# A macaron block on eight cores: Q first in the projections, the two tokens' pass moved from pair 16 to pair 48, and the last gate pass begun beside the last out-projection

## What was changed

- Projections: Q's weights are fetched in four quarters with a semaphore each instead of one transfer. Each tile does its four chunks of Q first, then K, then V; before it was K, Q, V. The first tile waits for each quarter, and for `wkv` only ahead of its fifth chunk. ScalarE moves its emptying of the turned Q and K behind V's chunk, and V's store is issued earlier in the order of its queue.
- Start of the attention: the first group of keys, queries and values is issued ahead of the small vectors, and the first loads of the pass of the two tokens are issued right after it. The pass starts at pair 48 instead of 16, and ends inside the pairs.
- End of the attention: the engines arrive at `phase` before the last 16 chunks of out-projection. GpSimd then issues the three small rows, and after that the gate's weights, one quarter as each column is done. The spreading of the two tokens' rows, the statistics and transposes of the first tiles run between the chunks. Tiles of the last pass are laid over buffers that are free by then, and the pass has its own PSUM banks (`px4`, `pg4`).
- Last gate pass: ScalarE normalises tile n+2 behind the four chunks of tile n; before, it normalised tile n+1 ahead of them.

The diff, cut to its core (the rest hands `sg4[sl]`, `x4[n % 6]` and the banks around under their new names, and moves both `project_out` functions out of `attend`, with `d_wb` waited to 16 instead of 32):

```diff
-CHAIN_FROM = 16
+CHAIN_FROM = 48
...
-            th1 = thought_space("1", sb3, NW[1])
+            encT = sb3("encT", [128, 2, NH, 512], BF16)
             xa = sb3("xa", [128, 2, D])
-            encT = sb3("encT", [128, 2, NH, 512], BF16)
...
+            th1 = thought_space("1", sb3, NW[1])
...
+            x4a = sb4("x4a", [128, 2, D])
+            u4 = sb4("u4", [128, 2, D])
+            x4b = sb4("x4b", [128, 2, D])
+            x4c = sb4("x4c", [128, 1, D])
+            sg4b = sb4("sg4b", [128, 2, D], BF16)
...
-            x4 = sb4("x4", [128, 6, D])
+            x4d = sb4("x4d", [128, 1, D])
...
-            sg4 = sb4("sg4", [128, 4, D], BF16)
-            u4 = sb4("u4", [128, 2, D])
+            sg4a = sb4("sg4a", [128, 2, D], BF16)
...
+                def store_v(m):
+                    s, it = divmod(m, TT)
+                    if m % 4 == 3:
+                        e.wait_ge(a_pj, 6 * m + 6)
+                        e.dma_start(vd[s, :, :, it - 3:it + 1, :].rearrange("k p i d -> p k (i d)"),
+                                    vq[:, :, :, :].rearrange("p k i d -> p k (i d)")).then_inc(d_vs, 16)
...
-                        e.wait_ge(a_pj, 6 * m + 6)
-                        e.dma_start(vd[s, :, :, it - 3:it + 1, :].rearrange("k p i d -> p k (i d)"),
-                                    vq[:, :, :, :].rearrange("p k i d -> p k (i d)")).then_inc(d_vs, 16)
...
+                        store_v(n - 1)
...
-                def store_piece(q):
-                    c, t = divmod(q, 4)
-                    e.wait_ge(v_op, 4 * (NT - 4) + q + 1)
-                    e.dma_start(rows_of(xs2, tile_at(NT - 4 + t))[:, c * 512:(c + 1) * 512], piece(q)).then_inc(
-                        d_to, 16)
-
+                load_group(0)
+                chain = thought(1)
+                next(chain)
                 e.wait_ge(g_zero, 4)
                 load_last(1, xs1)
                 load_norm(1, ("ing", "inb"))
-                load_group(0)
                 load_x(0)
                 load_x(1)
-                chain = thought(1)
                 for J in range(NJ):
                     g, i = divmod(J, 32)
...
+                for _ in chain:
+                    pass
+                arrive(e)
                 for q in range(16):
                     load_piece(q)
+
...
+                def store_piece(q):
+                    c, t = divmod(q, 4)
+                    e.wait_ge(v_op, 4 * (NT - 4) + q + 1)
+                    e.dma_start(rows_of(xs2, tile_at(NT - 4 + t))[:, c * 512:(c + 1) * 512], piece(q)).then_inc(
+                        d_to, 16)
+
+                def load(n):
+                    sl = n % 6
+                    if n == 3:
+                        e.wait_ge(d_to, 256)
+                    if n >= 6:
+                        e.wait_ge(d_y[sl], 16 * (n // 6))
+                    e.dma_start(x4[sl], rows_of(xs2, n)).then_inc(d_x4[sl], 16)
...
+                for n in range(3):
+                    load(n)
                 for q in range(16):
                     store_piece(q)
-                    for _ in range(8):
-                        next(chain, None)
-                for _ in chain:
-                    pass
-                e.wait_ge(d_to, 256)
...
-            end_phase(e, 3)
-            ffn2_last()
+            e.wait_ge(phase, 15)
+            last_out_and_ffn2()
...
-                e.dma_start(wbig[:, :, :], qkv_[:, :, :]).then_inc(d_wb, 16)
+                for c in range(4):
+                    e.dma_start(wbig[:, :, c * 512:(c + 1) * 512],
+                                qkv_[:, :, c * 512:(c + 1) * 512]).then_inc(d_gw[c], 16)
...
 
-                ln_in(0)
-                ln_in(1)
+                for c in range(4):
+                    if c == 3:
+                        ln_in(0)
+                        ln_in(1)
+                    e.wait_ge(p_op, 4 * (NT - 4) + 4 * c + 4)
+                    e.dma_start(wbig[:, :, c * 512:(c + 1) * 512],
+                                gwv[:, :, c * 512:(c + 1) * 512]).then_inc(d_w4[c], 16)
                 for n in range(NT + 1):
...
                 next(chain, None)
-            for q in range(16):
-                if q % 4 == 3:
-                    c = q // 4
-                    e.wait_ge(p_op, 4 * (NT - 4) + q + 1)
-                    e.dma_start(wbig[:, :, c * 512:(c + 1) * 512],
-                                gwv[:, :, c * 512:(c + 1) * 512]).then_inc(d_w4[c], 16)
-                for _ in range(8):
-                    next(chain, None)
             for _ in chain:
                 pass
...
-                    col = D if i == 0 else (i - 1) * 512
+                    col = i * 512
...
-                    if n:
-                        empty_qk(n - 1)
...
                         e.activation(vq[:, :, n % 4, :], pj[c % 4][:, :].rearrange("p (k d) -> p k d", d=HD),
                                      AF.Identity).then_inc(a_pj, 1)
+                    if n:
+                        empty_qk(n - 1)
...
                 for n in range(NT + 1):
-                    if n + 1 < NT:
-                        normalise(n + 1)
                     if n < NT:
                         for c in range(4):
                             q = n * 4 + c
                             e.wait_ge(p_g4, q + 1)
+                            if c == 0 and n == 2:
+                                e.wait_ge(d_to, 256)
                             if c == 0 and n >= 4:
                                 e.wait_ge(v_y, n - 3)
-                            e.activation(sg4[:, n % 4, c * 512:(c + 1) * 512], pg[q % 4][:, :], AF.Tanh,
+                            e.activation(sg4[n % 4][:, c * 512:(c + 1) * 512], pg4[q % 4][:, :], AF.Tanh,
                                          scale=0.5).then_inc(a_th4, 1)
+                    if n + 2 < NT:
+                        normalise(n + 2)
                     if n:
                         out_norm(n - 1)
...
             attend()
-            end_phase(e, 3)
+            arrive(e)
+            e.wait_ge(phase, 15)
...
-                build_bsel(bsel4)
-                in_stats(0)
-                in_stats(1)
-                spread(1, bcB4)
-                halve_out(1, gOB4, bOB4)
-                empty_x(0)
+                    seq(e.tensor_tensor(sg4[sl], sg4[sl], gOB4[:, :], ALU.mult))
...
+                rows = spread(1, bcB4)
+                for i in range(16):
+                    project_out(NU - 16 + i)
+                    if i == 1:
+                        e.wait_ge(phase, 15)
+                        build_bsel(bsel4)
+                    elif 2 <= i < 10:
+                        next(rows)
+                    elif i == 10:
+                        next(rows, None)
+                        in_stats(0)
+                    elif i == 11:
+                        in_stats(1)
+                    elif i == 12:
+                        halve_out(1, gOB4, bOB4)
+                    elif i == 14:
+                        empty_x(0)
...
                         e.wait_ge(v_last, 4)
-                        e.wait_ge(d_wb, 32)
...
+                    if n == 0 and i < 4:
+                        e.wait_ge(d_gw[i], 32)
+                    elif n == 0 and i == 4:
+                        e.wait_ge(d_wkv, 32)
                     for kt in range(KT):
-                        if i == 0:
-                            wt = wkv[:, kt, 0:KVW]
-                        elif i == 5:
-                            wt = wkv[:, kt, KVW:2 * KVW]
+                        if i < 4:
+                            wt = wbig[:, kt, i * 512:(i + 1) * 512]
                         else:
-                            wt = wbig[:, kt, (i - 1) * 512:i * 512]
+                            wt = wkv[:, kt, (i - 4) * KVW:(i - 3) * KVW]
...
                 turn_x(0)
-                e.wait_ge(d_wkv, 32)
-                e.wait_ge(d_wb, 16)
...
                     chunk(n, 3)
                     chunk(n, 4)
+                    chunk(n, 5)
                     if n:
                         turn_qk(n - 1)
-                    chunk(n, 5)
                 turn_qk(NT - 1)
...
-                for i in range(NU - NH, NU):
-                    for j in range(8):
-                        project_out(i, j)
-                        next(chain, None)
                 for _ in chain:
                     pass
...
-                spread(1, bsel4)
-                turn_x(0)
+                rows = spread(1, bsel4)
+                for i in range(16):
+                    for j in range(8):
+                        project_out(NU - NH + i, j)
+                    if i == 1:
+                        e.wait_ge(phase, 15)
+                    elif 2 <= i < 10:
+                        next(rows)
+                    elif i == 14:
+                        turn_x(0)
                 e.wait_ge(d_gb, 32)
                 for n in range(NT):
                     e.wait_ge(v_x4, 2 * n + 2)
                     for c in range(4):
```

(97 more changed lines are left out.)

43 lines of the change are left out of this document (15 added, 28 removed).

## The program it belongs to

```python
x = x + 0.5 * ffn(layernorm(x))
x = x + attn(layernorm(x))
x = x + 0.5 * ffn(layernorm(x))

def ffn(x):                       # D = 2048, H = 8192
    thought = layer_norm(x)[:, -1, :] @ agg_w + agg_b      # the last token of each sequence
    for _ in range(4):
        t = gelu(layer_norm(thought) @ d1_w + d1_b)
        thought = thought + (t @ d2_w + d2_b)
    broadcast = (thought @ bc_w + bc_b)[:, None, :]
    gate = sigmoid(x @ gate_w + gate_b)                    # every token
    return layer_norm(x + gate * broadcast)

def attn(x):
    q, k, v = rms_norm(x @ wq), rms_norm(x @ wk), x @ wv   # 16, 4 and 4 heads, rotary on q and k
    return softmax(q k^T / sqrt(128)) v @ wo
```

## The kernel as it stood

| | |
|---|---|
| time, median of 3 runs | 4904.33 us (lowest 4901.67) |
| profiled execution: its own time | 4912.8 us |
| profiled execution: span of the slowest core | 4911.7 us (eight cores: 4874.0 to 4911.7) |
| TensorE matmul busy | 3746.8 us, 76% |
| VectorE busy | 2829.1 us, 58% |
| ScalarE busy | 2160.2 us, 44% |
| mean granted TensorE clock, that core | 0.877 of full speed |
| DMA | 1098.40 MB, mean 224 GB/s |

### One profiled run, no edit

How to read it: one execution, slowest core, us unless ns; L and a number is a source line. 1 busy time by engine, 2 the same in 40 slices (tenths; PEclk the granted TensorE clock), 3 DMA queues, 4 the chain that set the end, 5 groups by cost and what they waited for, 6 DMA issues and landing times.

```text
span 4911.7 us, 68880 instructions; the slowest of 8 cores (4874.0 to 4911.7 us)
## 1 busy us (share of the span) xinstructions
PE 3746.8 (76%) x20569; PEld 1586.0 (32%) x20937; DVE 2829.1 (58%) x3465; ACT 2160.2 (44%) x3286; POOL 420.1 (9%) x880
## 2 busy tenths in 40 slices
PE   1377787843432989889758999999999999588887
PEld 0133333311100444444322333333333333243333
DVE  2122222200005777787458778788787777278877
ACT  1123332200001444444457777777777777033332
POOL 1000000000001111111100000000000000022322
PEclk7698788875555999999889999999999999799998
DMA  9999999999999356564375776786686683822232
GB/s 281 243 321 329 329 320 331 329 335 328 328 270 189 119 153 153 159 154 148 95 197 178 245 278 245 257 293 246 247 297 220 250 302 103 176 86 103 108 115 86
DMA packets 210659, 1098.40 MB, mean 224 GB/s; under 512 B 18936, under 2 KB 64048, under 8 KB 101760
## 3 DMA queue, kind: packets, MB, share of 16 engines
q1 hardware_dynamic: 177024, 995.33, 58.4%
q0 software_dynamic: 28672, 65.08, 9.2%
q10 hardware_dynamic: 4608, 33.56, 2.0%
HBM read 949.26 MB, written 226.49 MB: 239 GB/s over the span
## 4 chain that ended last, share of the span: by engine, by line
PE 39%; DMA 26%; DVE 16%; issue 6%; ACT 5%; POOL 3%; another core or an unknown queue 2%; SPq 1%; DVEq 0%; ACTq 0%; POOLq 0%
PE pS L1949 9%; PE pM L1981 8%; PE pO L1963 7%; PE pg L1849 7%; DMA stg<-d2w 6%; DMA stg<-d1w 5%; PE pA L1821 4%; DVE bst L1455 4%; DMA sgd<-sg 2%; DMA win<-d1bf 2%; DMA stgb<-d2bf 2%; DMA win<-d2bf 2%; ACT pP L1273 2%; PE pj L1919 2%
## 5 line engine op out<-in xcount | busy, mean ns | idle before, releaser
L1273 ACT ACTIVATE pP<-pS 128x512 bf16<-128x512 f32 x2048 | 1094.9, 594 | 378.7 <-PE pS L1949 308.1
L1620 DVE TENSOR_TENSOR acc<-acc,pP 128x1024 f32<-128x1024 f32 x768 | 939.5, 1223 | 226.2 <-ACT pP L1273 195.8
L1949 PE MATMUL pS<-qr,kr 128*128 128x512 bf16 x2048 | 649.5, 388 | 101.0 <-ACT pP L1273 77.9
L1981 PE MATMUL pM<-wbig,encT 128*128 128x512 bf16 x1999 | 586.6, 383 | 15.3 <-DVE encT L1634 11.8
L1963 PE MATMUL pO<-pP,vr 128*128 128x512 bf16 x1924 | 592.4, 385 | 6.7 <-ACT pP L1273 1.1
L1849 PE MATMUL pg<-wbig,xfm 128*128 128x512 bf16 x1982 | 506.1, 411 | 52.4 <-DMA wbig<-gw 41.1
L1849 PE MATMUL pg<-wbig,xf 128*128 128x512 bf16 x2000 | 470.9, 390 | 26.7 <-DVE xf L1680 20.1
L1919 PE MATMUL pj<-wbig,xf 128*128 128x512 bf16 x2000 | 448.7, 380 | 2.5
L1383 DVE CAST win<-stg 128x2048 bf16<-128x2048 f32 x72 | 88.9, 1236 | 483.2 <-DMA stg<-d2w 203.7
L1116 ACT ACTIVATE win<-stg 128x2048 bf16<-128x2048 f32 x72 | 137.4, 1909 | 428.8 <-DMA stg<-d2w 198.6
L1949 PEld LDWEIGHTS pS<-qr,kr 128*128 128x128 bf16 x2048 | 180.7, 99 | 449.1 <-issue 307.3
(11 more groups left out here) (188 smaller groups left out, 3948.3 us busy)
## 6 DMA issues: line engine op xcount, KB each, us to landing
win<-d1bf SPq DMA_DIRECT2D x192, 1024.0 KB, 8.8
win<-d2bf SPq DMA_DIRECT2D x164, 1024.0 KB, 9.7
stg<-d1w SPq DMA_DIRECT2D x64, 1024.0 KB, 22.1
stg<-d2w SPq DMA_DIRECT2D x64, 1024.0 KB, 21.7
xt<-x ACTq DMA_DIRECT2D x32, 1024.0 KB, 12.4
d1bf<-win SPq DMA_DIRECT2D x32, 1024.0 KB, 24.5
d2bf<-win SPq DMA_DIRECT2D x32, 1024.0 KB, 24.3
stgb<-d1bf SPq DMA_DIRECT2D x32, 1024.0 KB, 16.9
```

The lines of the kernel that those rows point to most:

```text
L1273: e.activation(pP[:, J % 4, i * 512:(i + 1) * 512], pS[kt % 3][:, :], AF.Exp, bias=-EXP_SHIFT, scale=1.0).then_inc(a_ex, 1)
L1620: e.tensor_tensor(acc[:, :], acc[:, :], pP[:, J % 4, :], ALU.add).then_inc(v_acc, 1)
L1949: e.matmul(pS[kt % 3][:, :], kr[:, sl, i * 128:(i + 1) * 128], qr[:, sl, :, h, :], start=True, stop=True).then_inc(p_s, 1)
L1981: q = e.matmul(pM[i % 2][:, :], encT[:, b % 2, kk, t * 128:(t + 1) * 128], wbig[:, kk, c * 512:(c + 1) * 512], start=(kk == 0), stop=(kk = ...
```

## Timing with the edit

Change in run time: -1.4%.

The changed kernel takes 0.9861 times the time of the kernel before, 95% interval 0.9837 to 0.9885. On the 4904.33 us of before that is 4836 us, 68 us less; the median of the changed kernel's own runs is 4835.54 us. It is faster beyond the interval, but by 1.4% and not by the 2.5% of the forecast, so it lies within the 2% band. The profiled execution has a span of 4826.8 us on its slowest core, and 4793.6 to 4826.8 us over the eight.

What follows compares the result with a forecast made beforehand. The prediction took TensorE, busy or waiting in ways the trace names, to bound the kernel; 60 + 22 + 14 + 25 = 121 us off 4904 gave about 4780 us, 4735 to 4845 in 8 of 10 cases.

Steps and rivals of the forecast that it cites:

- The last gate pass, 60 us: Last gate pass: normalising a tile earlier removes TensorE's 56.3 us wait for ScalarE's rows; largest term, about 60 us.
- The fear that VectorE would take over: Last gate pass: VectorE, not the hidden wait, sets the period; part of the slower case, about 4930 us.
- The passage from the out-projection to the gate, 22 us: Last out-projection to gate: first tile starts under the out-projection, its fourth chunk by about 4270 instead of 4292; 22 us.
- The start of the projections, 14 us: Projections' start: four chunks of Q slip under the 46.4 us wait for key and value weights; 14 us.
- The projections' other tiles, taken as unchanged: Projections after their start: the prediction gave no term for these tiles.
- the rival: Projections: V's store ahead of the loads delays them; moving it behind brings back about 50 us, about 4785 us.
- The start of the attention, 25 us net: Attention's start: first pairs flow, but the second group's keys queue behind 5 MB of loads; 25 us net of 63.

## Review

### Why the prediction was wrong, though its largest term came true

The forecast was 4780 us, 124 us less than before, and the kernel came to 4836, 68 us less: inside the range of 4735 to 4845, but little over half of the gain that was forecast, and not the 2% that was given a chance of 0.70. The step that failed is that it took the projections' tiles as unchanged: they became 46 us longer. The main cause of the measured outcome is one gain and one loss. The gain is the last gate pass, where ScalarE normalises a tile earlier: with that order put back in the changed kernel, the time was that of the kernel before (4943 and 4946 us against 4929 to 4940 on the same chip), and with that order alone in the kernel before, the stretch behind the out-projection fell from 663.5 to 580.7 us. The loss is in the projections, where the loads of the next tile were caught behind a store in their queue: with the loads moved ahead of that store and nothing else changed, the ratio went from 0.9861 to 0.9767, some 46 us, and that would be 4790 us.

Step by step:

- *The last gate pass, 60 us.* Right in its mechanism, and the term was too small: putting the order back in the changed kernel lengthened the stretch from 559.0 to 642.2 us, and the order alone in the kernel before shortened it by 83 us too. The forecast counted the wait that the trace names (56.3 us) and not what came with it. Its period of 19.4 us does not follow from its own figures (4277.6 to 4911 over 32 tiles is 19.8), but the trace has 19.3 in the steady tiles, and the changed kernel 16.4: 28 tiles with 2.9 us less are 81 us. In the kernel before, after such a wait of 2.61 us the granted clock was 0.67 during the transposes and 0.74 in the chunk behind them, and that chunk took 4.87 us instead of 3.62. Twelve of the 32 tiles on that core had such slow transposes; the changed kernel has none, and its granted clock in the pass is 0.99 instead of 0.95. As an estimate, 0.05 of the 580 us looked at is 29 us of clock and 0.01 of 500 is 5, so some 24 us came back beside the 56 of waiting. The fear that VectorE would take over, or keep the period near 17 us, did not come true: TensorE is busy 99% of the pass at 16.4 us a tile.
- *The passage from the out-projection to the gate, 22 us.* Right: with the normalisation's old order the stretch from the out-projection's end to the last gate product was 642.2 us instead of 663.5, which is 21 us for the earlier begin. The reason given was right too: the fourth chunk of the first tile still waits for the last quarter of the weights, 46 us after the out-projection's end instead of 70 (means of the eight cores). The out-projection itself became 3 us longer.
- *The start of the projections, 14 us.* Half right, and too large. Q's four chunks did slip under the wait for the key and value weights, which fell from 46.4 to 16.7 us, though the values' weights landed 95 us after their issue instead of 87.5. But the lead was gone by the fourth tile: from tile 0's transposes to tile 3's it took 102.8 us instead of 104.1. TensorE alone does not set the first tiles; the second tile's transposes waited 18.8 to 20.4 us for ScalarE's normalised rows. What the start did gain is 5 us ahead of tile 0's transposes, where the forecast had nothing: the first load of the stored sigmoid landed after 11.8 us instead of 16.7, as in all kernels with Q's weights in quarters and in none with one transfer. So the start gave some 6 us and not 14.
- *The projections' other tiles, taken as unchanged.* This is the step that failed. The forecast named the projections only for their first wait and never followed the store of Q and the move of ScalarE's emptying into the queue of the transfers. From tile 3 to tile 31 the changed kernel takes 784.5 us instead of 738.4. ScalarE empties the turned Q behind a normalisation for which it has to wait, so Q's store, which waits for the emptying, comes about 9 us later in its tile; the loads of `x` and of the stored sigmoid stand behind it in the same queue. They used to go out 4 to 8 us ahead of GpSimd's copy of 2 MB that comes in every third tile, and now go out 4 to 6 us behind it. Landing then takes 17 to 20 us instead of 7 or 8, VectorE waits (55.7 us in the eight waits of one core), and the tile takes 31 to 36 us instead of 26. V's store, which the change also moved ahead of the loads, was the rival: with it moved behind them the ratio stayed at 0.9852. With ScalarE's emptying put back, it was 0.9779, 40 of the 46 us; the few that are left were two tiles in which V's store held the loads until they were behind a copy.
- *The start of the attention, 25 us net.* Right in its mechanism, too large: the attention became 9 us shorter, and the way to its first scores 6 us, 15 in all. The second group did wait for its loads, though for its queries, 25.0 us, and not for its keys as forecast, and the first group's queries still waited 14.5 us; together with the last token's values the waits named fell from 62.9 to 39.5 us. With the pass begun at pair 16 again the attention took 9 to 13 us more, and the kernel about 0.4%, at the edge of what the runs can tell apart.

The pieces of the two profiles add up to 76 us (83 + 21 - 3 + 5 + 1 + 6 + 9 - 46). Without the last term they are 122, and that this is the 121 of the forecast is luck: the last pass was put 23 us too low, and the starts of the projections and of the attention together 18 us too high. The mean span of the eight cores fell by 80 us between the two profiles, the other 4 us being the first gated block, for which no run shows whether they are the change's. The measured 68 us are less than 80 because the profiled execution of the kernel before was its slowest (4912.8 us, median 4904.3) and that of the changed kernel its fastest (4827.9, median 4835.5).

The Trainium skill's page "DMA: Bandwidth & Descriptors", section "Rules for kernel authors", gives the rule for overlap as: issue the DMA early, compute, and wait late. The trace agrees: of the same load, an issue 12 us ahead of its use was enough in two tiles of three and not in the third, and issues 22 us ahead, as in the kernel before, let one tile wait from 1620 us on.

What is left open: with GpSimd's copies taken away or moved within the tile, the late loads alone should cost next to nothing; that was not tried, so that the copy is the other half of the collision rests on the traces (the eight tiles with a copy are the eight that wait on each core looked at, and loads issued 12 to 14 us ahead of their use with no copy near were in time) and not on a run. How much of the 3 us longer out-projection comes from the work mixed into it was not tried either.

### What to carry to other kernels

When a change moves an instruction on one engine, follow its semaphore into every queue that waits for it, and look at what stands behind the waiter: here a store that nobody was in a hurry for held back a load that everybody needed, until it fell behind another engine's copy, and a move of two lines that cost ScalarE nothing cost the kernel 40 us. Put loads ahead of the stores that wait for a late engine, wherever the buffers allow it. And when a wait of an engine recurs in each tile, count it as more than its own length if the granted clock falls behind it; here 56 us of waits were worth 83 us.

### What the runs showed of the hardware

A wait of under 3 us could cost TensorE its clock. It did so behind about half of the 28 waits of the pass, waits of 1.7 to 3.0 us; others of the same length cost nothing but themselves. The kernel before, last gate pass, busy time by stretch (engines as before, then granted clock, DMA share, GB/s):

```profile
4599.80:4610.20 10.40, 7.67 (x34) 3.15 (x34) 7.91 (x10) 4.90 (x4) 5.73 (x8) 1.00 0.25 102
4610.20:4611.50 1.30, 1.26 (x16) 1.29 (x17) 0.50 (x1) 0.74 (x2) 0.00 (x0) 0.67 0.78 202
4611.50:4616.40 4.90, 4.90 (x20) 1.89 (x17) 4.46 (x5) 0.00 (x0) 0.00 (x0) 0.74 0.39 161
4616.40:4620.50 4.10, 3.94 (x18) 1.61 (x18) 3.89 (x7) 0.60 (x1) 0.34 (x1) 1.00 0.00 0
```

The timeline of the same place, and then the same step in the changed kernel:

```profile
4610.24 1.51 PE L2026 MATMUL px<-ident,xn 128*128 128x128 bf16 x16 [2.61 <-ACT xn L1288]
4611.54 4.87 PE L1849 MATMUL pg<-wbig,xf 128*128 128x512 bf16 x16
```

```profile
4612.31 1.07 PE L2059 MATMUL px<-ident,xn 128*128 128x128 bf16 x16
4613.22 3.62 PE L1885 MATMUL pg<-wbig,xf 128*128 128x512 bf16 x16
```

The clock was at its full level through the wait and fell right behind it; 0.67 and 0.74 are means over stretches in which it stood at its half level (1.2 of 2.4 GHz) for a part. The transposes cost 0.44 us more and the chunk 1.25 us more than in the changed kernel, on top of the 2.61 us of waiting. The Trainium skill's page "TensorE: Matmul & The Clock Gate", section "What's actually happening", puts it so: "the default state is throttled, and activity releases the throttle." The trace agrees: 0.67 and 0.74 behind the pause, and 1.00 from 4616.40 on.

The other thing is how much a transfer's landing depends on a few microseconds of order. The load of the sigmoid, 512 KB, took a median of 7.6 us from issue to landing in the changed kernel's projections (1620 to 2360 us), and 19.0 us when it was issued 5.7 us behind a copy of 2,048 KB on another engine's queue, with the tile's other loads and stores around it; from 2119 to 2144 us the DMA engines were busy 94% of the time at 220 GB/s.

```profile
2119.00:2144.00 25.00, 21.75 (x129) 10.83 (x127) 14.99 (x27) 11.16 (x15) 1.94 (x6) 1.00 0.94 220
```
